# Delta rule of a linear-attention layer: the steps of projection, state walk and routes placed by a table, squares of keys and queries made in another way

## The chip, the cores and the metric

One core of one Trainium2 chip runs the whole program. The core has five engines that each work through a row of instructions of their own: TensorE (PE, with its weight loads as PEld), VectorE (DVE), ScalarE (ACT), GpSimd (POOL) and SyncE (SP, which only starts transfers here). An engine runs ahead until an instruction waits for a semaphore that another engine raises. The metric is the device time of one execution in microseconds, and less is better. All times below are of one profiled execution, unless runs are named.

## The reference

Two layers work on x of 8 x 512 rows of 256 numbers. The first layer adds to x an attention by the gated delta rule and a tree-routed network; the second adds a linear attention and a block with a mixture of experts. The change lies in the delta rule, whose core is

```
beta  = sigmoid(x @ Wb) * 2.0
alpha = exp(-exp(A_log) * softplus(x @ Wa + dt_bias))
q = silu(conv(x @ Wq))   k = silu(conv(x @ Wk))   v = silu(conv(x @ Wv))   # causal, 4 taps
q = q / max(|q|, 1e-6)   k = k / max(|k|, 1e-6)                            # per head of 128
for t in range(512):
    state = alpha * (state - beta * (state k) k^T) + beta * v k^T
    out_t = state q
out = out * rsqrt(mean(out^2) + 1e-5) * o_norm_w * silu(x @ Wg)
return out @ Wo
```

with 8 heads, keys of 128 and values of 64 numbers. The routes of the tree network (three trees of depth 8 that read the same normalized x) are found beside it: every row walks down eight nodes, is ranked by its leaf, and is written to the place of its rank.

## The kernel before, in words

**Calls.** The delta rule (class Delta) is computed in 16 calls: 8 batches by 2 groups of 4 heads. A call holds 512 rows in four tiles of 128. Within a tile the recurrence is turned into products with the inverse of a triangular matrix. The four tiles of a call are inverted two at a time, so that a call has two inversions (`pair` 0 and 1), and 32 of them follow one another.

**An inversion** has 30 places. Four are the setup: products of the gates and of keys with keys and queries on TensorE (L649 to L676), exponentials on ScalarE (L689, with a table load), the matrices M and D on VectorE (L706, L711). Two more copy the diagonal blocks (Mc, L794 on ScalarE, L853 on VectorE), put a unit matrix under them (`copy_predicated` L861) and split the result into X (L839 on ScalarE, and VectorE). Then come five levels of four places each. In a level TensorE transposes Xc (L738) and forms T (L747), ScalarE copies the transposed tile (L802) and T as TB in four parts (L809), TensorE forms Z (L758), VectorE takes it by `copy_predicated` (L870), and ScalarE (L839) and VectorE split it for the next level. Four places at the end make the 64-blocks (L766 to L779, L820 to L829, L877 and L881). GpSimd clears blocks of X (L902) and copies the unit matrix into Xc (L905).

**The projection of the call ahead** (`project_*`) runs beside the two inversions of a call, in 50 steps of a counter u. Ten items, two of v and one for each k and q of four heads, go one after another: four products on TensorE (L523) into one of banks 6 and 7, the first tap of the convolution on ScalarE (L568), three taps on VectorE (L616), and Silu on ScalarE for two items at a time (L573, with table loads). An item's product waits until the taps of the item before the last have emptied its bank. Then two gate products (L532, both into bank 6) with Silu (L578), two transposes of v (L542) with copies (L583), and eight steps that turn keys and queries alternately: four transposes (L552) and, on ScalarE, four squares of 128x128 that also sum each row (L594). VectorE multiplies the turned keys with the decay (kdec, L622). At the end a chain on VectorE (L625 to L630) bounds and inverts the sums, ScalarE takes the root (L600), and GpSimd scales v (L643). GpSimd also weights the gate (L639).

**The state** (`state_*`) of a pair of tiles runs beside the inversion that follows: per tile three products on TensorE (S with q and k at L921 and L923, the R product at L930, the state and output products at L937 and L939) with seven operations on VectorE between them (L957 to L974). After the second pair the output is squared (POOL L1016), summed (DVE L979 to L981), rooted (ACT L999), scaled (DVE L987) and gated (POOL L1021).

**The routes** (class Routes) give 155 steps a tree, for three trees in turn: four rounds of 23 steps in which TensorE makes the logits (L1183) and VectorE takes them (L1209) and walks the tree, 28 steps of ranking, and 27 of seating, in which GpSimd runs groups of indirect transfers (L1362 and L1369).

**What sets the order.** Each engine's row is written by the same function, `walk`: it goes through the inversion place by place and lets the other three lists advance by rates, `last` and `here` (state of the pair before) at 0.5 or 0.64, `ahead` (projection) at 0.67, 0.8 or 1.34, `beside` (routes) at 0.62 steps a place. What is left over at the end of a call is run there. Since the same counts hold on every engine, a step's products, copies and taps stand a fixed number of steps apart (ITEM, ITEM + 1, ITEM + 2), and where that puts them in a level is a result of the rates.

## Time and profile before

| | us |
|---|---|
| runs | 4325.43, 4329.7, 4336.67 |
| median | 4329.7 |
| profiled execution | 4315.32 |
| its span | 4313.3 |
| TensorE busy | 3343.8 (78%) |
| VectorE busy | 2223.1 (52%) |
| ScalarE busy | 1718.1 (40%) |
| GpSimd busy | 730.8 (17%) |

The span is the time from the first to the last instruction in the trace; the shares are of the span. They are means over stages with different limits: the program first normalizes x, then runs the delta rule with the routes, then the tree networks and the second layer. The page has the span also in 40 equal slices, in which each digit is the busy share in tenths and PEclk the TensorE clock that was granted, in tenths of full speed:

```profile
PE   4588887888887788887377777316659999999998
DVE  5456676566667556675134533704433444544444
ACT  1455665665566566663022211002113433323331
POOL 0000012510002500012412310142310110101110
PEclk9989998898998899985588988658778999999999
```

A slice is 107.8 us, so that the delta rule, which ends near 2096 us, fills about the first nineteen.

### The profile page before, as it was taken

Reading aid. Unit: us, or ns where it says so; the run is one execution under the profiler, and the core shown is the slowest. Engines: PE = TensorE matmul, PEld = TensorE weight load, DVE = VectorE, ACT = ScalarE, POOL = GpSimd, SP = SyncE. Lnnn points to the kernel's source line nnn. Section 1 sums busy time; section 2 is a strip of 40 time slices with the busy share of each in tenths; the row PEclk is TensorE's granted clock in tenths of the full one; section 3 lists DMA queues with packets and bytes.
Section 4 is the critical chain, followed back from the end, with each engine's and each line's share of the span. In section 5 each row is a group of like instructions: output and inputs, shape, how many; then the busy total and the mean of one; then the engine's idle time right before and its main releaser. Section 6 shows DMA issues by size and latency. Waiting matters only on the chain. (4 is left out here: it accounts for less than half of the span.)

```text
span 4313.3 us, 62556 instructions
## 1 busy us (share of the span) xinstructions
PE 3343.8 (78%) x23196; PEld 2332.8 (54%) x23196; DVE 2223.1 (52%) x4914; ACT 1718.1 (40%) x4163; POOL 730.8 (17%) x724
## 2 busy tenths in 40 slices
PE   4588887888887788887377777316659999999998
PEld 4356655666665566656266655215534555555554
DVE  5456676566667556675134533704433444544444
ACT  1455665665566566663022211002113433323331
POOL 0000012510002500012412310142310110101110
PEclk9989998898998899985588988658778999999999
DMA  4200001400001400001378834257640000000000
GB/s 134 90 16 16 21 7 35 152 21 16 11 11 36 151 16 21 16 7 47 130 248 268 268 129 140 68 181 246 219 156 16 20 25 25 11 20 21 20 16 15
DMA packets 230107, 330.71 MB, mean 77 GB/s; under 512 B 34353, under 2 KB 154801, under 8 KB 229425
## 3 DMA queue, kind: packets, MB, share of 16 engines
q1 hardware_dynamic: 188080, 234.29, 17.0%
q0 software_dynamic: 22528, 67.26, 4.3%
q10 hardware_dynamic: 19200, 25.17, 1.6%
q8 instruction: 189, 3.10, 0.3%
q14 instruction: 110, 0.89, 0.1%
HBM read 224.68 MB, written 101.97 MB: 76 GB/s over the span
## 5 line engine op out<-in xcount | busy, mean ns | idle before, releaser
L523 PE MATMUL banks<-s_d_xT,s_w_qkvg 128*128 128x512 f32 x640 | 357.6, 687 | 25.0 <-DMA s_d_xT<-xnT 18.1
L2320 ACT ACTIVATE s_g_pT<-banks 128x1536 f32<-128x1536 f32 (+1 forms) x96 | 152.9, 1592 | 447.6 <-PE banks L2208 447.6
L616 DVE SCALAR_TENSOR_TENSOR s_d_kq<-banks,s_conv_w,s_d_kq 128x511 f32<-128x511 f32 (+2 forms) x384 | 286.3, 747 | 46.6 <-ACT s_d_kq L568 36.0
L2284 DVE TENSOR_REDUCE s_g_nmax<-banks 128x4 f32<-128x512 f32 (+3 forms) x128 | 188.0, 1489 | 191.5 <-PE banks L2192 191.5
L2633 PE MATMUL banks<-s_m_we,s_m_tT 128*128 128x512 f32 x512 | 233.9, 602 | 3.5 <-DVE s_m_x L2696 3.2
L839 ACT ACTIVATE s_d_X<-s_d_Xc 32x256 f32<-32x256 f32 x320 | 131.9, 412 | 253.4 <-DVE s_d_Xc L870 182.7
L1561 PE MATMUL banks<-s_q_xsT,s_q_w 128*128 x1008 | 169.1, 294 | 66.7 <-DMA s_q_w<-w12p 49.0
L1561 PEld LDWEIGHTS banks<-s_q_xsT,s_q_w 128*128 128x128 f32 x1008 | 160.2, 206 | 98.6 <-issue 85.0
L1471 PE MATMUL banks<-c_ident,s_q_xs 128*128 128x128 f32 x256 | 46.4, 327 | 209.2 <-DMA s_q_xs<-xs 201.3
L523 PEld LDWEIGHTS banks<-s_d_xT,s_w_qkvg 128*128 128x128 f32 x640 | 126.3, 217 | 143.3 <-issue 127.3
L809 ACT ACTIVATE s_d_TB<-banks 32x256 f32<-32x256 f32 x512 | 190.1, 371 | 14.8 <-PE banks L747 10.2
L1587 ACT ACTIVATE s_q_hT<-banks,s_q_w 128x128 f32<-128x128 f32 x252 | 92.3, 367 | 259.6 <-PE banks L1561 254.0
L1362 POOL DMA_INDIRECT s_r_work<-b,s_r_leafi x128 | 128.4, 1003 | 353.0 <-DVE s_r_leafi L1288 278.4
L1638 POOL DMA_INDIRECT tree<-s_q_acc,s_q_toki x128 | 124.5, 972 | 357.8 <-DVE s_q_acc L1621 325.2
L706 DVE SCALAR_TENSOR_TENSOR s_d_M<-banks,s_d_kinds,s_d_E 128x128 f32<-128x128 f32 x256 | 78.1, 346 | 192.7 <-ACT s_d_E L689 134.8
L1611 DVE SCALAR_TENSOR_TENSOR s_q_hm<-s_q_lrow,s_q_w,s_q_hT 128x128 f32<-128x128 f32 x252 | 88.2, 351 | 160.4 <-ACT s_q_hT L1587 146.4
L758 PE MATMUL banks<-s_d_TB,s_d_XT 128*32 128x128 f32 x2304 | 116.5, 308 | 65.2 <-ACT s_d_TB L809 63.8
L1572 PE MATMUL banks<-s_q_w,s_q_hm 128*128 128x256 f32 x504 | 163.1, 408 | 2.6 <-DVE s_q_hm L1611 2.4
L568 ACT ACTIVATE s_d_kq<-banks,s_conv_w 128x512 f32<-128x512 f32 x128 | 87.9, 686 | 180.7 <-PE banks L523 180.0
L1183 PE MATMUL banks<-s_r_nw,s_r_xT 128*128 128x256 f32 x512 | 132.8, 410 | 31.3 <-DMA s_r_xT<-yT 28.7
L1471 PEld LDWEIGHTS banks<-c_ident,s_q_xs 128*128 128x128 f32 x256 | 35.6, 169 | 215.2 <-issue 185.6
L2633 PEld LDWEIGHTS banks<-s_m_we,s_m_tT 128*128 128x128 f32 x512 | 93.4, 191 | 106.5 <-issue 98.8
(367 smaller groups left out, 7835.8 us busy)
## 6 DMA issues: line engine op xcount, KB each, us to landing
s_q_w<-w12p SPq DMA_DIRECT2D x252, 257.0 KB, 4.0
s_q_xs<-xs SPq DMA_DIRECT2D x32, 516.0 KB, 5.3
s_q_acc<-xs SPq DMA_DIRECT2D x32, 512.0 KB, 4.3
s_r_xT<-xfT SPq DMA_DIRECT2D x12, 1024.0 KB, 6.6
s_r_work<-xf SPq DMA_DIRECT2D x24, 512.0 KB, 3.8
og<-s_d_o SPq DMA_DIRECT2D x16, 512.0 KB, 3.0
s_b_og<-og SPq DMA_DIRECT2D x8, 1024.0 KB, 9.2
s_x_in<-x SPq DMA_DIRECT2D x8, 512.0 KB, 4.7
```

Of the source, the lines that this page charges most:

```text
L523: ins = e.matmul(bk[6 + j % 2][:], w[:, par, c, self.COL[what] + h * P:self.COL[what] + (h + 1) * P], xT[:, c, :], start=(c == 0), stop=(c ...
L616: e.scalar_tensor_tensor(d[:, a:], bk[6 + j % 2][:, 0:SEQ - a], cw[:, par, k0 + 3 - a:k0 + 4 - a], d[:, a:], ALU.mult, ALU.add).then_inc(s ...
L809: ins = e.activation(TB[r, :, :, h, :].rearrange("p c b n -> p (c b) n"), bk[0][r, 0:256].rearrange("p (a n) -> p a n", n=32), ACT.Copy)
L839: ins = e.activation(self.block(self.X, b, b), self.Xc[32 * b:32 * b + 32], ACT.Copy)
L1183: ins = e.matmul(self.banks[u % NB][:, (t % 2) * LEAVES:(t % 2) * LEAVES + LEAVES], self.xT[:, c, t * P:(t + 1) * P], self.nw[:, c, :], st ...
L1362: e.indirect_dma_start(self.xr[c % 2][:, t, BIAS:ROW], None, D["b2"], index(self.leafi, 4 * c + t)).then_inc(self.biased[c % 2], 16)
L1561: ins = e.matmul(bk[Q % 3][:, 0:P], self.w12[j][:, c * P:(c + 1) * P], self.xsT[F % 2][:, c, ds(at[Q], P)], start=(c == 0), stop=(c == 1))
L1572: e.matmul(bk[3 + q % 3][:, 0:DIM], self.hm[q % 4][:], self.w12[q % self.U][:, 258:], start=True, stop=True).then_inc(self.output, 1)
L1638: e.indirect_dma_start(D[f"tree{F}"], bass.IndirectOffsetOnAxis(self.toki[F % 2][:, t:t + 1].bitcast(U32), 0), self.acc[:, t * DIM:(t + 1) ...
L2284: e.tensor_reduce(self.nmax[:, t, :].rearrange("p (k d) -> p k d", k=4)[:, :, 16], psum[:, 0:4, a:a + (t + 1) * P], AX.X, ALU.max, negate= ...
L2320: e.activation(self.pT[c][:], psum[:, 0:4, 0:self.COLUMNS[c]], ACT.Exp).then_inc(self.exped, 1)
L2633: ins = e.matmul(bk[q][:], tT[:, c, t * P:(t + 1) * P], self.we[:, c, (2 * half + q) * 512:(2 * half + q + 1) * 512], start=(c == 0), stop ...
```

## The change

**Order.** The rates go. `walk` reads three tables that say for each of the 30 places of an inversion how many steps of state, projection and routes stand behind it: `WALKS` (one for the state of a first pair, one for that of a second), `PROJECTION` and `ROUTES`. In them A is the place after T of each level (6, 10, ... 26), B the place after TB, C the place after Z, and D the place after the split. The projection now has three steps at place 5, three at each B and one at each D, so that an item, which takes three steps, has its product, its first tap and its three taps at fixed places of a level. The projection has 56 steps; items, gates, v and keys begin at steps 0, 29, 35 and 41.

**Gates.** The two gate products go into banks 6 and 7 instead of both into 6, each behind the taps of the item that had the bank. The transfer of x for the next batch moves from the first step of a batch's projection to a late step of the one before.

**Squares of keys.** ScalarE squares the turned keys of a tile in one instruction of 128x512 (new L600) and VectorE sums the four heads (`tensor_reduce`, new L631). The product with the decay, one instruction of VectorE, becomes four scaled copies on ScalarE (new L604).

**Sums of queries.** The queries are no longer transposed. GpSimd squares q of a head (128x512, new L657) and TensorE multiplies the four tiles of it with a column of ones (new L564), which gives the sums in bank 6, where VectorE reads them.

**Two small moves.** The unit matrix is copied into Xc by ScalarE (new L809) instead of GpSimd, and the state is cleared by VectorE (new L976) instead of GpSimd.

```diff
-    STEPS, ITEM, GATE, VALUE, TURN = 50, 2, 22, 26, 30
+    STEPS, ITEM, GATE, VALUE, TURN = 56, 0, 29, 35, 41
+    A, B, C, D = (tuple(range(6 + k, 30, 4)) for k in range(4))
+    PROJECTION = {5: 3} | dict.fromkeys(B, 3) | dict.fromkeys(D, 1)
+    WALKS = ({3: 1, 5: 1} | dict.fromkeys(A[1:], 1) | dict.fromkeys(C[:5], 1), {3: 1, 5: 1, 27: 1, 28: 1, 29: 4} | dict.fromkeys(A[1:], 1) | dict.fromkeys(C[:5], 1))
+    ROUTES = {3: 1, 5: 1} | dict.fromkeys(A, 1) | dict.fromkeys(D, 1) | {29: 2}
...
-        j = (u - first) // 2
-        return j if (u - first) % 2 == 0 and 0 <= j < count else None
+        j = (u - first) // 3
+        return j if (u - first) % 3 == 0 and 0 <= j < count else None
...
-                if q == 0:
-                    e.wait_ge(self.tap, 3 * (10 * n + 9))
-                else:
-                    e.wait_ge(self.gate_made, 2 * n + 1)
+                e.wait_ge(self.tap, 3 * (10 * n + 9 + q))
...
-                    ins = e.transpose(bk[7 - k][:, h * P:(h + 1) * P], kq[:, h, k, t * P:(t + 1) * P], g.ident[:])
-                ins.then_inc((self.k_turned, self.q_turned)[k], 1)
+                    ins = e.transpose(bk[7][:, h * P:(h + 1) * P], kq[:, h, 0, t * P:(t + 1) * P], g.ident[:])
+                ins.then_inc(self.k_turned, 1)
+            h = self.at(u, self.TURN, H)
+            if h is not None:
+                if h == 0:
+                    e.wait_ge(self.v_made, 2 * n + 1)
+                e.wait_ge(self.q_squared, 4 * n + h + 1)
+                for t in range(TPB):
+                    ins = e.matmul(bk[6][:, t * H + h:t * H + h + 1], self.square[:, 1].rearrange("p h n -> p (h n)")[:, t * P:(t + 1) * P], g.ones[:, 0:1], start=True, stop=True)
+                ins.then_inc(self.q_summed, 1)
...
-                    ins = e.activation(self.square[:, k, h, :], bk[7 - k][:, h * P:(h + 1) * P], ACT.Square, accum_out=self.sums[:, k, H * t + h:H * t + h + 1])
-                ins.then_inc(squared, 1)
+                e.activation(self.square[:, 0], bk[7][:].rearrange("p (h n) -> p h n", h=H), ACT.Square).then_inc(self.k_squared, 1)
+                for h in range(H):
+                    ins = e.activation(self.kdec[par][:, t, h, :], bk[7][:, h * P:(h + 1) * P], ACT.Copy, scale=self.kd[par][:, 5, t, h:h + 1])
+                ins.then_inc(self.kdec_made, 1)
...
-                e.tensor_tensor(self.kdec[par][:, t], bk[7][:].rearrange("p (h n) -> p h n", h=H), self.kd[par][:, 5, t, :, None].broadcast_to((P, H, P)), ALU.mult).then_inc(self.kdec_made, 1)
+                e.tensor_reduce(self.sums[:, H * t:H * t + H], self.square[:, 0], AX.X, ALU.add).then_inc(self.k_summed, 1)
...
+            h = self.at(u, self.TURN - 2, H)
+            if h is not None:
+                q = self.kq[n % 3][:, h, 1, :]
+                e.tensor_tensor(self.square[:, 1].rearrange("p h n -> p (h n)"), q, q, ALU.mult).then_inc(self.q_squared, 1)
...
+        e.activation(Xc[:], self.g.eye[:, None, :].broadcast_to((P, 2 * H, 32)), ACT.Copy).then_inc(self.eye_set, 1)
...
-        e.tensor_copy(self.Xc[:], self.g.eye[:, None, :].broadcast_to((P, 2 * H, 32))).then_inc(self.eye_set, 1)
...
-            side_by_side((next(main) for _ in range(6)), (last, 0.5), (ahead, 0.67))
-            side_by_side(main, (last, 0.64), (ahead, 0.8), (beside, 0.62))
...
+            for pair in range(2):
+                for k, _ in enumerate(invert(e, n, pair)):
+                    for steps, places in ((last, self.WALKS[1 - pair]), (ahead, self.PROJECTION), (beside, self.ROUTES)):
+                        for _ in range(places.get(k, 0)):
+                            next(steps, None)
+                finish(last)
+                last = state(e, n, pair)
+            finish(ahead)
```

How that stands in the engines' rows is shown at three places. First ScalarE's row at the setup of the second inversion of the first call, before and then after; E0 and E1 are the exponentials of the two tiles, kq1 the keys and queries and gate1 the gate of the call ahead, Mc and X the blocks of the inversion.

```order
L689 ACT_TABLE_LOAD
L689 ACTIVATE s_d_E0<-banks,s_d_kinds0 128x128 x4
L573 ACT_TABLE_LOAD
L573 ACTIVATE s_d_kq1<-s_d_kq1 128x512 x2
L578 ACTIVATE s_d_gate1<-banks 128x512
L689 ACT_TABLE_LOAD
L689 ACTIVATE s_d_E1<-banks,s_d_kinds0 128x128 x4
L578 ACT_TABLE_LOAD
L578 ACTIVATE s_d_gate1<-banks 128x512
L583 ACTIVATE s_d_v1<-banks 128x512
L794 ACTIVATE s_d_Mc<-s_d_M 32x256 x2
```

```order
L809 ACTIVATE s_d_Xc<-c_eye 128x256
L707 ACT_TABLE_LOAD
L707 ACTIVATE s_d_E0<-banks,s_d_kinds0 128x128 x4
L707 ACTIVATE s_d_E1<-banks,s_d_kinds0 128x128 x4
L816 ACTIVATE s_d_Mc<-s_d_M 32x256 x2
L861 ACTIVATE s_d_X<-s_d_Xc 32x8x32 x2
L580 ACTIVATE s_d_kq1<-banks,s_conv_w 128x512
L824 ACTIVATE s_d_XT<-banks 128x256
L831 ACTIVATE s_d_TB<-banks 32x8x32 x4
L585 ACT_TABLE_LOAD
L585 ACTIVATE s_d_kq1<-s_d_kq1 128x512 x2
L590 ACTIVATE s_d_gate1<-banks 128x512
```

Silu and both gates moved from between and behind the exponentials to behind the TB copies of the first level, with the two table loads around them; a first tap (L580) stands between split and transposed copy.

Second, TensorE's row at the fourth level of the second inversion of the second call, before and then after; Xc is what is transposed, L747 (new L765) forms T, L758 (new L776) forms Z, and kq2 is of the call ahead.

```order
L738 MATMUL banks<-c_ident,s_d_Xc 128x128 x2
L747 MATMUL banks<-s_d_X,s_d_Mc 32x128 x8
L552 MATMUL banks<-c_ident,s_d_kq2 128x128 x4
L921 MATMUL banks<-s_d_S,s_d_kq1 128x64 x4
L923 MATMUL banks<-s_d_S,s_d_kq1 128x64 x4
L758 MATMUL banks<-s_d_TB,s_d_XT 32x128 x8
L552 MATMUL banks<-c_ident,s_d_kq2 128x128 x4
```

```order
L941 MATMUL banks<-s_d_S,s_d_kq1 128x64 x4
L943 MATMUL banks<-s_d_S,s_d_kq1 128x64 x4
L556 MATMUL banks<-c_ident,s_d_kq2 128x128 x4
L564 MATMUL banks<-c_ones,s_d_square 128x1 x4
L756 MATMUL banks<-c_ident,s_d_Xc 128x128 x2
L765 MATMUL banks<-s_d_X,s_d_Mc 32x128 x8
L556 MATMUL banks<-c_ident,s_d_kq2 128x128 x4
L564 MATMUL banks<-c_ones,s_d_square 128x1 x4
L776 MATMUL banks<-s_d_TB,s_d_XT 32x128 x8
```

The state's first products moved from between T and Z to ahead of the level's transposes; the turn of a key tile stays between T and Z, and the sums of a head of queries stand behind it.

Third, GpSimd's row where the rows of the first tree are seated, before and then after; L639 (new L650) weights the gate, L657 is a square of the queries, L643 (new L661) scales v, and L1362 and L1369 (new L1380 and L1387) are indirect transfers.

```order
L639 TENSOR_TENSOR s_d_gate1<-s_d_gate1,c_L0_attn_o_norm_w 128x1024
L1009 MEMSET s_d_S 128x256
L1362 DMA s_r0_work<-b2,s_r0_leafi 128x256 x8
L1369 DMA xs0<-s_r0_work,s_r0_posi 4096x514 x4
L1362 DMA s_r0_work<-b2,s_r0_leafi 128x256 x4
L1369 DMA xs0<-s_r0_work,s_r0_posi 4096x514 x4
L1362 DMA s_r0_work<-b2,s_r0_leafi 128x256 x4
L1369 DMA xs0<-s_r0_work,s_r0_posi 4096x514 x4
L643 TENSOR_TENSOR s_d_v1<-s_d_v1,s_d_norm 128x1024
```

```order
L650 TENSOR_TENSOR s_d_gate1<-s_d_gate1,c_L0_attn_o_norm_w 128x1024
L1380 DMA s_r0_work<-b2,s_r0_leafi 128x256 x4
L1387 DMA xs0<-s_r0_work,s_r0_posi 4096x514 x4
L657 TENSOR_TENSOR s_d_square<-s_d_kq2 128x512
L1380 DMA s_r0_work<-b2,s_r0_leafi 128x256 x4
L1387 DMA xs0<-s_r0_work,s_r0_posi 4096x514 x4
L657 TENSOR_TENSOR s_d_square<-s_d_kq2 128x512 x3
L1380 DMA s_r0_work<-b2,s_r0_leafi 128x256 x4
L1387 DMA xs0<-s_r0_work,s_r0_posi 4096x514 x4
```

The squares came into the row, the first and the second of them each behind a group of eight indirect transfers; the memset of the state left it.

## Rows read from the trace of the kernel before

**Rows 1.** Stretches: us, then busy us (instructions) by engine, PEclk, DMA share, GB/s
```profile
142.00:197.00 55.00, 30.27 (x95) 14.66 (x96) 24.16 (x33) 22.13 (x74) 2.36 (x1) 1.00 0.28 96
197.00:2060.00 1863.00, 1531.71 (x12383) 1122.02 (x12381) 1172.56 (x2542) 1098.86 (x3073) 316.05 (x327) 0.87 0.11 36
```

**Rows 2.** Last product of an inversion, line 779: ns min/median/max, first and last start
```profile
L779 PE MATMUL banks<-s_d_Pf,s_d_E x512: 218/218/366, 254.6 to 2059.7; 64*64 64x64 f32 x171
```

**Rows 3.** Stretches: a quiet second inversion, and the last inversion
```profile
1200.30:1247.60 47.30, 38.15 (x383) 31.21 (x382) 24.12 (x67) 36.71 (x125) 2.77 (x3) 0.89 0.06 16
2006.90:2060.00 53.10, 43.01 (x333) 35.02 (x332) 23.56 (x59) 20.71 (x51) 24.74 (x26) 0.58 0.37 121
```

**Rows 4.** Timeline of VectorE in that second inversion: start us, us, instruction [idle before]
```profile
1215.28 0.45 DVE L861 COPY_PREDICATED s_d_Xc<-c_mask,s_d_XT 128x256 f32<-128x256 uint32 x1
...
1226.49 0.45 DVE L870 COPY_PREDICATED s_d_Xc<-c_mask,banks 128x256 f32<-128x256 uint32 x1 [1.89 <-PE banks L758]
...
1231.61 0.44 DVE L870 COPY_PREDICATED s_d_Xc<-c_mask,banks 128x256 f32<-128x256 uint32 x1 [2.61 <-PE banks L758]
```

**Rows 5.** Timeline of ScalarE in its setup
```profile
1201.83 1.28 ACT L689 ACT_TABLE_LOAD   x1 [3.81 <-PE banks L662]
...
1204.28 1.28 ACT L573 ACT_TABLE_LOAD   x1
...
1207.22 1.28 ACT L689 ACT_TABLE_LOAD   x1
```

**Rows 6.** Groups by line, 225 to 2000 us: busy us, mean ns, idle before
```profile
L594 ACT ACTIVATE s_d_square<-banks 128x128 f32<-128x128 f32 x480 | 126.1, 272 | 8.8 <-PE banks L552 6.2
...
L1183 PE MATMUL banks<-s_r_nw,s_r_xT 128*128 128x256 f32 x384 | 97.2, 398 | 2.5 <-DVE s_r_work L1209 2.5
...
L689 ACT ACT_TABLE_LOAD x45 | 57.7, 1283 | 122.4 <-PE banks L662 122.1
...
L1016 POOL TENSOR_TENSOR s_d_o<-s_d_o 128x1024 f32<-128x1024 f32 x15 | 29.8, 1989 | 579.6 <-DVE s_d_o L974 579.6
...
L957 DVE TENSOR_TENSOR s_d_R<-banks,s_d_kinds 128x256 f32<-128x256 f32 x60 | 25.3, 422 | 28.7 <-PE banks L923 27.6
```

**Rows 7.** Timeline of TensorE, ScalarE and VectorE in two later inversions
```profile
973.33 0.66 PE L552 MATMUL banks<-c_ident,s_d_kq 128*128 128x128 f32 x4
...
1047.41 0.69 ACT L568 ACTIVATE s_d_kq<-banks,s_conv_w 128x512 f32<-128x512 f32 x1 [0.34 <-PE banks L523]
...
1048.00 1.14 ACT L573 ACTIVATE s_d_kq<-s_d_kq 128x512 f32<-128x512 f32 x2
...
1048.72 1.98 PE L523 MATMUL banks<-s_d_xT,s_w_qkvg 128*128 128x512 f32 x4
...
1049.33 0.83 ACT L839 ACTIVATE s_d_X<-s_d_Xc 32x256 f32<-32x256 f32 x2 [0.20 <-DVE s_d_Xc L870]
...
1049.94 2.31 DVE L616 SCALAR_TENSOR_TENSOR s_d_kq<-banks,s_conv_w,s_d_kq 128x511 f32<-128x511 f32 x3
...
1051.42 1.10 PE L937 MATMUL banks<-s_d_U,s_d_kdec 128*128 128x64 f32 x8
1051.59 1.52 ACT L809 ACTIVATE s_d_TB<-banks 32x256 f32<-32x256 f32 x4
```

**Rows 8.** Timeline of GpSimd and VectorE near 960 us
```profile
960.44 2.35 POOL L639 TENSOR_TENSOR s_d_gate<-s_d_gate,c_L_attn_o_norm_w 128x1024 f32<-128x1024 f32 x1 [12.81 <-ACT s_d_gate L578]
...
961.11 2.37 DVE L853 COPY s_d_Mc<-s_d_M 32x256 f32<-32x256 f32 x2
```

**Rows 9.** A step of the routes on VectorE, and its waits in all: us, times, longest
```profile
342.99 0.69 DVE L1209 SCALAR_TENSOR_TENSOR s_r_work<-banks,s_r_nb 128x512 f32<-128x512 f32 x1 [8.76 <-PE banks L1183]
...
DVE s_r_work L1209 <- PE banks L1183: 105.0, 44, 8.8
```

**Rows 10.** Timeline of GpSimd while the first tree is seated
```profile
756.12 0.99 POOL L1362 DMA_INDIRECT s_r_work<-b,s_r_leafi  x1 [2.24 <-DMA xs<-s_r_work,s_r_posi]
...
768.17 0.99 POOL L1362 DMA_INDIRECT s_r_work<-b,s_r_leafi  x1 [2.15 <-DVE s_r_work L1335]
```

More of the change, by code:

```diff
@@ L449, in __init__ @@
         self.vT = sb("d_vT", [P, 2, SEQ])
-        self.square, self.sums = sb("d_square", [P, 2, H, P]), sb("d_sums", [P, 2, TPB * H])
+        self.square, self.sums = sb("d_square", [P, 2, H, P]), sb("d_sums", [P, TPB * H])
         self.norm, self.inv2, self.eq = sb("d_norm", [P, TPB * H]), sb("d_inv2", [P, TPB * H]), two("eq", [P, TPB * H])
@@ L520, in project_tensor @@
                 elif n:
-                    e.wait_ge((self.q_squared, self.kdec_made)[j], 4 * n)
+                    e.wait_ge((self.scaled, self.kdec_made)[j], 4 * n)
                 for c in range(KC):
@@ L577, in project_scalar @@
                 e.wait_ge(self.gated, 2 * n + q + 1)
-                e.activation(self.sgw[par][:, 2 * q:2 * q + 2, :], bk[6][:].rearrange("p (t n) -> p t n", t=2), ACT.Silu).then_inc(self.gate_made, 1)
+                e.activation(self.sgw[par][:, 2 * q:2 * q + 2, :], bk[6 + q][:].rearrange("p (t n) -> p t n", t=2), ACT.Silu).then_inc(self.gate_made, 1)
             if r is not None:
@@ L582, in project_scalar @@
                 e.wait_ge(self.v_turned, 2 * n + r + 1)
[L583 removed]
+                e.activation(self.v[par][:, 2 * r:2 * r + 2], bk[6 + r][:].rearrange("p (t h n) -> p t h n", t=2, h=H), ACT.Copy).then_inc(self.v_made, 1)
             if t is not None:
[L585 to L590 removed]
+                e.wait_ge(self.k_turned, 4 * n + t + 1)
                 if 4 * n + t:
[L592 removed]
+                    e.wait_ge(self.k_summed, 4 * n + t)
+                e.activation(self.square[:, 0], bk[7][:].rearrange("p (h n) -> p h n", h=H), ACT.Square).then_inc(self.k_squared, 1)
+                if t == 0:
+                    e.wait_ge(self.kd_in[par], 16 * (n // 2 + 1))
                 for h in range(H):
[L594 to L596 removed]
+                    ins = e.activation(self.kdec[par][:, t, h, :], bk[7][:, h * P:(h + 1) * P], ACT.Copy, scale=self.kd[par][:, 5, t, h:h + 1])
+                ins.then_inc(self.kdec_made, 1)
+            if u == self.TURN + 13:
                 if n:
@@ L599, in project_scalar @@
                 e.wait_ge(self.scaled, 4 * n + 1)
-                e.activation(self.norm[:], self.sums[:, 0], ACT.Sqrt).then_inc(self.norm_root, 1)
+                e.activation(self.norm[:], self.sums[:], ACT.Sqrt).then_inc(self.norm_root, 1)
             yield
@@ L606, in project_vector @@
         for u in range(self.STEPS):
-            j, t = self.at(u, self.ITEM + 2, 10), self.at(u, self.TURN + 2, 2 * TPB)
+            j, t = self.at(u, self.ITEM + 2, 10), self.at(u, self.TURN + 2, TPB)
             if j is not None:
@@ L951, in state_vector @@
         flat = lambda t: t[:].rearrange("p t h v -> p (t h) v")
+        if pair == 0:
+            if n:
+                e.wait_ge(me, 28 * n)
+                e.wait_ge(self.QS, 4 * n)
+            e.memset(S[:], 0.0).then_inc(self.S_zero, 1)
         for t in (2 * pair, 2 * pair + 1):
@@ L1005, in state_gpsimd @@
         par = n % 2
-        if pair == 0:
-            if n:
-                e.wait_ge(self.stepped, 28 * n)
-            e.memset(self.S[:], 0.0).then_inc(self.S_zero, 1)
         for _ in range(12):
@@ L1048, in walk @@
             ahead = project(e, n + 1) if n + 1 < self.CALLS else iter(())
-            main, here = invert(e, n, 0), state(e, n, 0)
-            side_by_side((next(main) for _ in range(6)), (last, 0.5), (ahead, 0.67))
-            side_by_side(main, (last, 0.64), (ahead, 0.8), (beside, 0.62))
-            finish(last)
-            main = invert(e, n, 1)
-            side_by_side((next(main) for _ in range(6)), (ahead, 1.34))
-            side_by_side(main, (here, 0.5), (ahead, 0.8), (beside, 0.62))
-            finish(here, ahead)
-            last = state(e, n, 1)
+            for pair in range(2):
[6 more added lines that the diff above has]
+            finish(ahead)
         finish(last)
```

63 lines of the change are left out of this document (29 added, 34 removed).

## The prediction, made before the changed kernel had run

> **What bounds the kernel now.** I read the stretches first: the delta rule with its first projection fills 142 to 2096 us of the span, and the change touches nothing behind it. In the 1863 us of its 16 calls TensorE is busy 1532, VectorE 1173 and ScalarE 1099 us [rows 1]: no engine is full, so the stage is set by a chain that walks over three of them, and by what stands in their queues ahead of it. The last instruction of an inversion (L779) is issued first near 254.6 and last near 2059.7 us, 31 inversions apart: 58.2 us for an inversion, 116.4 for a call of two [rows 2]. Then the links of the chain. A level runs from one copy_predicated (L870) to the next, and in a quiet inversion that is 5.1 us [rows 4]: two splits on ScalarE 0.83 and four TB copies 1.52 [rows 7], the copy 0.45, the rest T and Z on TensorE and hand-over. A quiet second inversion of a call takes 47.3 us [rows 3], of which 15.0 lie between the first product at 1200.3 and L861 at 1215.28 [rows 4], since ScalarE loads tables three times there: Exp, Silu, Exp [rows 5]. Last, what makes others longer: an inversion of 58.2 us on average cannot be the quiet chain. In the first of a call VectorE holds three taps of an item (2.31 us) ahead of the copy, and a step of the routes there can wait for a product that TensorE has far back in its own row: 8.76 us at 343 us, 105.0 us in 44 waits in all [rows 7, 9].
>
> **The change part by part.** I walk along the new order of the four engines with these durations, at full clock, without the routes, and add those after.
>
> *Prices.* An item of the projection is 1.9 us on TensorE (L523 x4, 1.98 modelled), 0.69 plus half of 1.14 on ScalarE, 2.31 on VectorE; a half of a state step on TensorE 1.0 (L937, 1.10 modelled); four transposes 0.66 [rows 7]. Each of VectorE's state operations is 0.42 [rows 6]. New operations: four products with one column for the sums lie between the four transposes (0.66) and the eight passes of L937 (1.10), I take 0.9, nearest to L937, since the weights are as large. Squares of 128x512 at once on ScalarE and four scaled copies: the 128x128 activation is 272 ns as one of a row [rows 6], so the four copies are 1.1; the square lies between one of those and L568's 0.69, I take 0.6. The square of 128x512 on GpSimd lies between 0 and the 1989 ns of twice its size; I take 1.0. VectorE's sum of 128x512 lies between 0.42 for half the size [rows 6] and 0.77, a tap of that size; I take 0.65, nearer the tap. Copy of the unit matrix on ScalarE: at most 0.69, I take 0.4, hidden while ScalarE waits for the first product (3.8 us idle at 1201.83 [rows 5]); memset of the state on VectorE 0.2.
>
> *First inversion.* Setup 10.4 us: from the 15.0 above go the 4.2 that two loads, Silu and a gate take between the exponentials (1204.28 to 1208.5 [rows 5]) and 1.8 of a gate product (as large as an item, 1.98) behind which TensorE's last products stand, which leaves 9.0; and the closing chain of the projection (sum, maximum, Sqrt load) keeps ScalarE 1.4 longer. Level 1: the split 1.1, four state operations 1.6 and the taps of two items 2 x 2.3 are in VectorE's row ahead of the copy: 7.4. Level 2: ScalarE has split 1.3, table load 1.28, Silu of two 1.14, transposed copy 0.4, TB 1.52, tap 0.69, and VectorE's three taps follow only then: 8.9. Level 3 hides its item: 4.8. Level 4: a late split and taps after TB: 7.7. End: level 5, 64-block, one more item: 11.2. Sum 50.4.
>
> *Second inversion.* Setup 12.9, against 15.0 now: the same 6.0 go, but Sqrt of the last outputs and two items' taps at the end of the inversion before hold ScalarE and VectorE 3.9 longer. Level 1: TensorE's second gate product waits for the taps of the last item, which stand behind the four state operations, and Z stands behind it: 7.7. Levels 2 and 3: 4.7 and 5.2. Level 4 is the weak place: the transposes of the second key tile and the sums (0.66 and 0.9) are in TensorE's row between T and Z, and they wait until ScalarE has squared and copied the first tile, which it does after TB (1.7); with 3.6 of state, transposes and sums ahead of T it comes to 9.9 instead of 5.1. End: two key tiles more on ScalarE: 11.6. Sum 52.0. So of the 16 query transposes a call that go, nothing is gained: 4 x 0.66 out, 4 x 0.9 in, on TensorE.
>
> *Routes and clock.* A call has 30 places for the routes, as many as it has steps now. TensorE's part is 97.2 us in 15 calls [rows 6], 6.5 a call; I put 4.3 of it on the path. The first of VectorE's steps is 0.69 [rows 9], most are shorter; at some 7 of the 30 places VectorE is what the chain waits for (level 1, level 4, both setups), at 0.45: 3.2. The 105 us of waiting go down to little, as both rows now have such a step at the same place. The granted clock of the 16 calls is 0.87 [rows 1], between TensorE's levels 1.2 and 2.4 GHz, and 0.58 in the last inversion, which has no projection [rows 3]: where TensorE idles long it falls. The new first inversion leaves TensorE no gap of 2 us, the second three; I add 4.0. A call: 50.4 + 52.0 + 4.3 + 3.2 + 4.0 = 113.9, against 116.4: 2.5 less, 38 in 15 calls. In the last call, without projection, only the order of state and routes counts: 5 less. The opening projection alone (55 us [rows 1]): as much serial work before as after, 0.
>
> *GpSimd.* Its row has the four squares where before it had nothing that TensorE needs at once. While a tree's rows are seated, eight indirect DMAs stand between its other steps: one group begins at 756.12, the next at 768.17, 12 us behind it [rows 10]. The first and second square of a call come behind such a group; the row is then some 4 to 9 us late for the sums, three times: 22 us more. In other calls a square of 1.0 fits into a level.
> A product of GpSimd over 2.35 us at 960.44 holds two short copies of VectorE that began at 961.11: they take 2.37 [rows 8], where two products over as many columns take 0.84 [rows 6]. The Trainium skill, "SBUF — State Buffer", section Who interferes with whom, states the rule behind it: the two engines share one port pair, held whole by whoever comes first, and a fast copy waits its turn. The trace agrees (the 2.37 us); it speaks against the change, by up to 4 x 1.0 us a call, 62 in all, if each square met a split.
> I take 5 us for such meetings, since the squares cover 4 of 114 us and the splits under 0.84 of a level.
>
> *Sum.* -38 - 5 + 0 + 22 + 5 = -16 us. The profiled execution took 4315.3 (span 4313.3), 14.4 less than the median 4329.7 of the runs; taken to that: 4329.7 - 16 = 4314.
>
> **The rivals.** *The filling works better than I add up.* Routes and clock took the difference between 116.4 and the quiet chain; if TensorE stays at 2.4 GHz and the routes lie wholly in gaps, of 11.5 us added some 5.5 go: 15 x 5.5 = 83, and the time is 4231. For it: 105 us of waits with one cause that the new order removes [rows 9], and the 0.58 where nothing fills. Against it: TensorE's work in the first inversion is then 47 of 50 us.
> *GpSimd's row decides (slower).* Seven of the groups of eight DMAs stand ahead of a square in the three seatings. I let most of each lie beside other work; if the row is late by more than the 36 us that lie between an inversion's start and the first sum, each costs nearly its full 12: 7 x 11 = 77 instead of 22, and with 15 us for the held copies 65 more: 4379. For it: the seating holds GpSimd for 9 x 12 = 108 us, nearly a whole call, already now [rows 10], and the squares come on top. Against: the groups wait for data too, so some slack is there.
> *It only moves waits.* Level 4 of the second inversion and its level 1 (7.4 over the quiet chain) eat what the first gains, routes as dear as now: 4330.
>
> **How the numbers follow.** Forecast 4314, chance 0.34; its own range 4275 to 4355. Better filling 4231: 0.30. GpSimd 4379: 0.24. Only moved 4330: 0.12. A difference under 0.3% (13 us) cannot be told from none. Faster by more: all of the second, half of the first (0.18), for 4314 lies 3 us inside that bound: 0.48. Slower by more: the third, a seventh of the first (0.05), a few of the last (0.02): 0.31. Within: 0.21. The unknown prices (sums 0.66 to 1.10, squares 0 to 1.99, sum on VectorE 0.42 to 0.77) are worth 16 x 4 x 0.5 = 32 us either way at most. The range takes in both outer cases less a little: 4225 to 4395.
>
> **What would show it.** Right: 15 second loads of Exp gone (45 to about 31) and 15 of Silu; VectorE's waits for the routes' products well under 105 us; the fourth level of second inversions near 10 us and the first near 8, the setup shorter than 15.0; ScalarE's group of 128x128 squares replaced by 64 squares and 256 copies; in the seatings, TensorE's sums waiting for GpSimd. Wrong: second inversions near 47 us at best (then the waits in levels 1 and 4 are not there), first ones still near 64, or sums that wait for GpSimd in every call.

## Result: 2.5% slower

The changed kernel takes 4429.8 us (median of 10 runs, 4412.0 to 4440.7) against 4323.0 for the kernel before: a ratio of 1.0248, 95% interval 1.0223 to 1.0273. Forecast were 4314, a little faster, and a range of 4225 to 4395. Its profiled execution took 4425.5 us, with a span of 4423.8, 110.5 more than before. The slices of its page, then the stretch of the calls, the last product of an inversion, and the groups that the change made (line, engine, operation, xcount | busy us, mean ns | idle before):

```profile
PE   4588888788888888887767768507458999999998
...
DVE  5355666455577555575324444614333344544444
...
ACT  1454554544555545554312222002113333334331
...
POOL 0001112411112510113302220052310110111110
...
PEclk6777877787887888887578889759779899999999
```

```profile
197.00:2060.00 1863.00, 1563.35 (x11774) 1157.87 (x11774) 1124.82 (x2441) 966.06 (x2242) 339.86 (x313) 0.82 0.10 33
...
L797 PE MATMUL banks<-s_d_Pf,s_d_E x512: 217/218/363, 250.8 to 2206.5; 64*64 64x64 f32 x171
```

```profile
L564 PE MATMUL banks<-c_ones,s_d_square 128*128 128x1 f32 x448 | 85.0, 311 | 13.0 <-POOL s_d_square L657 13.0
...
L604 ACT ACTIVATE s_d_kdec<-banks,s_d_kinds 128x128 f32<-128x128 f32 x224 | 63.7, 371 | 0.7
...
L657 POOL TENSOR_TENSOR s_d_square<-s_d_kq 128x512 f32<-128x512 f32 x56 | 60.2, 1075 | 294.5 <-PE banks L564 294.4
...
L631 DVE TENSOR_REDUCE s_d_sums<-s_d_square 128x4 f32<-128x512 f32 x56 | 38.3, 683 | 64.2 <-ACT s_d_square L600 64.2
...
L707 ACT ACT_TABLE_LOAD x28 | 35.9, 1283 | 24.9 <-PE banks L680 24.4
...
L600 ACT ACTIVATE s_d_square<-banks 128x512 f32<-128x512 f32 x56 | 33.4, 597 | 22.1 <-PE banks L556 16.1 <-DVE s_d_sums L631 4.6
```

(2206.5 - 250.8) / 31 = 63.1 us an inversion, where 58.2 stood before [rows 2]. In the same stretch of 1863 us TensorE got through 11,774 products instead of 12,383, at a granted clock of 0.82 instead of 0.87 [rows 1]. The distances between the first products of the setups tell the two inversions apart, and they went opposite ways. From here on "low share" is the part of a stretch in which the clock rows show 1.2 GHz, the lower of the two levels.

| mean of 15 calls | first inversion, us | low share | second, us | low share |
|---|---|---|---|---|
| before | 64.9 | 0.20 | 52.0 | 0.24 |
| after | 56.7 | 0.13 | 69.6 | 0.57 |

That is 9.35 us a call, 140 in 15, and 7 in the last call. 36 come back behind the last inversion, of which experiment 6 tells more.

One second inversion shows both troubles. First its two halves and the end of the second (columns as in [rows 1]), then what lies around the fall of its clock, then the timeline of its fourth level:

```profile
251.90:283.10 31.20, 26.03 (x206) 19.57 (x206) 17.16 (x50) 19.25 (x43) 3.35 (x2) 0.85 0.15 52
...
283.10:316.00 32.90, 28.97 (x204) 26.49 (x204) 11.32 (x24) 13.39 (x38) 3.12 (x3) 0.50 0.00 1
...
297.70:316.00 18.30, 17.90 (x130) 16.64 (x130) 7.37 (x14) 8.95 (x26) 1.05 (x2) 0.50 0.00 1
```

```profile
269.30:273.90 4.60, 2.44 (x30) 1.80 (x30) 1.71 (x6) 4.48 (x11) 1.58 (x1) 1.00 0.88 316
274.00:318.30 44.30, 39.72 (x284) 35.17 (x285) 15.85 (x37) 18.62 (x49) 4.78 (x5) 0.50 0.01 3
318.40:332.00 13.60, 11.02 (x71) 8.24 (x70) 12.20 (x29) 8.04 (x21) 3.44 (x3) 1.00 0.00 1
```

```profile
282.98 0.45 DVE L892 COPY_PREDICATED s_d_Xc<-c_mask,banks 128x256 f32<-128x256 uint32 x1 [3.25 <-PE banks L776]
...
286.31 1.06 PE L556 MATMUL banks<-c_ident,s_d_kq 128*128 128x128 f32 x4
...
287.16 1.71 PE L564 MATMUL banks<-c_ones,s_d_square 128*128 128x1 f32 x8
...
288.73 0.67 PE L756 MATMUL banks<-c_ident,s_d_Xc 128*128 128x128 f32 x2
...
290.47 1.53 ACT L831 ACTIVATE s_d_TB<-banks 32x256 f32<-32x256 f32 x4 [0.66 <-PE banks L765]
...
292.65 1.14 ACT L604 ACTIVATE s_d_kdec<-banks,s_d_kinds 128x128 f32<-128x128 f32 x4
...
293.94 1.09 PE L556 MATMUL banks<-c_ident,s_d_kq 128*128 128x128 f32 x4 [3.53 <-ACT s_d_kdec L604]
...
294.82 1.71 PE L564 MATMUL banks<-c_ones,s_d_square 128*128 128x1 f32 x8
...
296.46 1.08 PE L776 MATMUL banks<-s_d_TB,s_d_XT 128*32 128x128 f32 x16
...
297.60 0.44 DVE L892 COPY_PREDICATED s_d_Xc<-c_mask,banks 128x256 f32<-128x256 uint32 x1 [4.19 <-PE banks L776]
```

The level takes 14.6 us from copy to copy. The forecast's picture is there: turn and sums stand ahead of the level's transposes, and again between T and Z, where TensorE waits 3.53 us for the scaled copies. What is not there is the clock: in the last stretch TensorE is busy for 17.90 of 18.30 us and is granted 1.2 GHz throughout. Four transposes (0.66 us in [rows 7]) take 1.09, a group of sums 1.71. The clock did not fall there: it fell at 274.0, in level 2, behind 4.6 us of which TensorE was busy for 2.44, and came back only at 318.3, in the setup of the next inversion.

### The profile page after: what moved, and what is told of

It is laid out like the page before. It is cut to its first block and busy times, and to the rows that moved or that the text cites. A ratio compares the mean times of both kernels' runs of the same rounds, so it can differ in the third digit from the quotient of the medians.

```text
span 4423.8 us, 62367 instructions
## 1 busy us (share of the span) xinstructions
PE 3496.9 (79%) x23452; PEld 2468.9 (56%) x23452; DVE 2222.1 (50%) x4930; ACT 1642.1 (37%) x3447; POOL 784.8 (18%) x740
## 5 line engine op out<-in xcount | busy, mean ns | idle before, releaser
L1380 POOL DMA_INDIRECT s_r_work<-b,s_r_leafi x128 | 128.7, 1005 | 344.3 <-DVE s_r_leafi L1306 278.9
L1201 PE MATMUL banks<-s_r_nw,s_r_xT 128*128 128x256 f32 x512 | 145.6, 439 | 47.9 <-DMA s_r_xT<-yT 28.7
L776 PE MATMUL banks<-s_d_TB,s_d_XT 128*32 128x128 f32 x2304 | 126.9, 326 | 57.4 <-ACT s_d_TB L831 55.0
L892 DVE COPY_PREDICATED s_d_Xc<-c_mask,banks 128x256 f32<-128x256 uint32 x128 | 56.2, 439 | 205.9 <-PE banks L776 203.5
L776 PEld LDWEIGHTS banks<-s_d_TB,s_d_XT 128*32 128x32 f32 x2304 | 71.6, 125 | 142.6 <-ACT s_d_TB L831 99.1
L1201 PEld LDWEIGHTS banks<-s_r_nw,s_r_xT 128*128 128x128 f32 x512 | 109.2, 222 | 73.6 <-DVE s_r_work L1227 23.0
```

Source lines behind the costliest of these rows:

```text
L776: ins = e.matmul(bk[2][32 * b:32 * b + 32, c * P:(c + 1) * P], XT[:, c, 32 * b:32 * b + 32], TB[:, c, b if l < 5 else b - 1].rearrange("p ...
L1201: ins = e.matmul(self.banks[u % NB][:, (t % 2) * LEAVES:(t % 2) * LEAVES + LEAVES], self.xT[:, c, t * P:(t + 1) * P], self.nw[:, c, :], st ...
L1380: e.indirect_dma_start(self.xr[c % 2][:, t, BIAS:ROW], None, D["b2"], index(self.leafi, 4 * c + t)).then_inc(self.biased[c % 2], 16)
```

## Experiments

All ratios are to the kernel before, on the same chip. Its medians beside the experiments are 4321.8 to 4329.6 us, so that the times of two experiments can be some 8 us apart for that alone. Edits are shown by their main lines, with "..." for what is left out.

**1. Which part costs: the sums or the tables.** Four kernels. `e1_wide`: the changed kernel with idle products behind each group of sums.

```diff
+                for t in range(TPB):
+                    ins = e.matmul(bk[6][:, 128:256], self.square[:, 1].rearrange("p h n -> p (h n)")[:, t * P:(t + 1) * P], g.ident[:], start=True, stop=True)
```

> The changed kernel with four more products of 128 columns on TensorE behind each step of sums; nobody reads what they write. Clock theory (the second inversions are long because TensorE, left with one-column sums where before it turned queries, is granted 1.2 GHz from the third level on): the added work of 16 x 0.66 us at full clock, 2.6 a call and 40 us in all by itself, raises the granted clock of the last levels from about 0.6 to over 0.8 and the kernel gets faster than the changed one, 4390 us or less. Queue theory (what stands in TensorE's row between T and Z costs its own time and its waits, whatever the clock): 40 to 80 us slower than the changed kernel, 4470 or more.

Measured 4465.6 us, ratio 1.0315 (1.0253 to 1.0378): 36 slower than the changed kernel and 4 under what the queue theory asked for, which is within the interval. The low share of second inversions fell from 0.57 to 0.46, but their mean rose from 69.6 to 72.4 us: the added products stand between T and Z too. The clock theory's time was missed, and the run says little about the other, since it adds work at the same place.

`e2_qturn`: queries turned and squared as the keys are, nothing of them on GpSimd.

```diff
+                for h in range(H):
+                    ins = e.transpose(bk[6][:, h * P:(h + 1) * P], kq[:, h, 1, t * P:(t + 1) * P], g.ident[:])
+                ins.then_inc(self.q_turned, 1)
...
+                e.activation(self.square[:, 1], bk[6][:].rearrange("p (h n) -> p h n", h=H), ACT.Square).then_inc(self.q_squared, 1)
...
+                e.tensor_reduce(self.qsums[:, H * t:H * t + H], self.square[:, 1], AX.X, ALU.add).then_inc(self.q_summed, 1)
```

> The changed kernel with its queries treated as its keys: four transposes a tile on TensorE into bank 6, one square of 128x512 on ScalarE, one sum on VectorE; no squares on GpSimd, no one-column sums. The tables of places stay. Clock theory: the clock in the last three levels of second inversions is back near that of the kernel before (0.9), second inversions fall from 69 us to 60 or less, total 4290 to 4360. Queue theory: ScalarE and VectorE get 0.6 and 0.7 us more per tile in the same levels, TensorE as many products as it loses; second inversions stay over 66 us and only the waits for GpSimd in three calls go, 4400 to 4440.

4350.0 us, 1.0050 (1.0020 to 1.0080). Second inversions 63.3 us, low share 0.45. The time is in the clock theory's range, the second inversions are 3 us over it: something else is long there.

`e3_qsum`: the kernel before with the squares on GpSimd and the one-column sums alone, under the old rates.

```diff
-                    ins = e.transpose(bk[7 - k][:, h * P:(h + 1) * P], kq[:, h, k, t * P:(t + 1) * P], g.ident[:])
+                    e.wait_ge(self.q_squared, 4 * n + h + 1)
+                    for t in range(TPB):
+                        ins = e.matmul(bk[6][:, t * H + h:t * H + h + 1], self.square[:, 1].rearrange("p h n -> p (h n)")[:, t * P:(t + 1) * P], g.ones[:, 0:1], start=True, stop=True)
...
+                e.tensor_tensor(self.square[:, 1].rearrange("p h n -> p (h n)"), q, q, ALU.mult).then_inc(self.q_squared, 1)
```

> The kernel before, with its old order by rates, and one part of the change alone: queries squared on GpSimd and summed by one-column products on TensorE. Clock theory: the second inversions lose the clock in their levels and go from 52 us to 58 or more, total 4400 to 4450. Queue theory (the order by tables is what costs): nothing on TensorE's path changes, ScalarE is freed of 16 x 0.48 us a call, total 4290 to 4330. Theory of GpSimd's row: 20 to 40 us slower, all in the three calls in which a tree is seated.

4500.9 us, 1.0396 (1.0346 to 1.0445), more than any theory asked for. Second inversions 62.7 us, low share 0.62. The sums alone cost more than the whole change.

`e4_rates`: the changed kernel under rates.

```diff
+            side_by_side((next(main) for _ in range(6)), (last, 0.5), (ahead, 0.75))
+            side_by_side(main, (last, 0.64), (ahead, 0.9), (beside, 0.62))
...
+            side_by_side((next(main) for _ in range(6)), (ahead, 1.5))
+            side_by_side(main, (here, 0.5), (ahead, 0.9), (beside, 0.62))
```

> The changed kernel with its new squares, sums and gates, but laid out by the rates of the kernel before (0.75 and 0.9 in the first, 1.5 and 0.9 steps a place in the second inversion, for 56 steps instead of 50). Clock theory: the sums are the same, so the clock of second inversions stays low and the total over 4390. Queue theory (the tables cost): the total falls back to 4300 to 4350.

4488.0 us, 1.0353 (1.0309 to 1.0397). With the tables the same work takes 4429.8: the tables gain 58 us, and the theory that they cost falls. Most of the gain is not in the inversions: under these rates 17 steps of the routes are left over behind the last one, which costs 52 us there (experiment 6). In the traces 15 calls take 1919.7 us with rates and 1894.5 with tables, 25 less; first inversions get 10.4 us shorter by the tables and second ones 8.7 longer.

**2. The sums' clock or the sums' work.** Each product of the sums streams 124 columns of ones, offset by a column per head, so that head h's sum is left in column h of its tile, where VectorE reads it. Weights, number of products and places stay.

```diff
-                    ins = e.matmul(bk[6][:, t * H + h:t * H + h + 1], self.square[:, 1].rearrange("p h n -> p (h n)")[:, t * P:(t + 1) * P], g.ones[:, 0:1], start=True, stop=True)
+                    ins = e.matmul(bk[6][:, t * P + h:t * P + h + 124], self.square[:, 1].rearrange("p h n -> p (h n)")[:, t * P:(t + 1) * P], g.ones[:, 0:124], start=True, stop=True)
```

`e6_widesum` does this to the changed kernel, `e7_bef_widesum` to `e3_qsum`.

> The changed kernel; each product of the sums streams 124 columns of ones instead of one, with the same weights and the same number of products, so that a sum stands in 124 columns of which VectorE reads one. Clock theory (products that load weights and stream one column keep TensorE busy and yet let the granted clock fall to 1.2 GHz): the low share of second inversions falls from 0.57 to 0.45 or less, as with turned queries, second inversions from 69.6 to 66 us or less, total 4340 to 4390. Theory that the sums cost by their own work: more columns make the 16 steps dearer, 0.2 us or more each, 4430 to 4480.

> The kernel before with the query sums on GpSimd and TensorE, as in the run that took 4500.9 us, but with 124 columns a product instead of one. Clock theory: low share of second inversions back from 0.62 to 0.35 or less, second inversions from 63 to 56 us or less, total 4400 or less. Theory that the waits for GpSimd's squares or the weight loads made that run slow: as slow or slower, 4490 or more.

4350.5 us (1.0071, 1.0037 to 1.0105) instead of 4429.8; 4368.5 us (1.0118, 1.0061 to 1.0175) instead of 4500.9. The same second inversion of `e3_qsum` and of `e7_bef_widesum` as stretches, then the line of the sums in each (ns min/median/max):

```profile
1299.70:1361.50 61.80, 53.74 (x398) 45.56 (x396) 26.43 (x67) 32.54 (x93) 9.24 (x10) 0.65 0.05 12
```

```profile
1221.00:1270.50 49.50, 39.99 (x398) 33.51 (x396) 26.57 (x67) 32.63 (x93) 6.87 (x7) 0.90 0.06 15
```

```profile
L559 PE MATMUL banks<-c_ones,s_d_square x512: 211/352/374, 188.2 to 2125.7; 128*128 128x1 f32 x171
```

```profile
L559 PE MATMUL banks<-c_ones,s_d_square x512: 269/275/576, 187.9 to 1991.7; 128*128 128x124 f32 x171
```

398 products in both; with more columns to stream TensorE is busy 14 us less, at a granted clock of 0.90 instead of 0.65, and even the wide products take less at their median, 275 against 352 ns, since most of them have the higher clock; at that clock a product of one column takes 250. The theory that the sums cost by their own work falls. In the changed kernel this is worth 79 us; second inversions go from 69.6 to 64.1, low share 0.35. TensorE's waits for GpSimd's squares are not what changed: 16.6 us in 4 waits and 17.1 in 6.

**3. What else the second inversions hold.** `e8_qturn_rates` is `e2_qturn` under the rates of `e4_rates` (the two edits shown there together); `e5_hybrid` is `e2_qturn` with the tables in first inversions only.

```diff
+            main = invert(e, n, 1)
+            side_by_side((next(main) for _ in range(6)), (ahead, 1.34))
+            side_by_side(main, (here, 0.5), (ahead, 0.95), (beside, 0.62))
```

> The new squares of keys and turned queries (no sums on TensorE, no squares on GpSimd), laid out by the rates of the kernel before. Beside the run with tables (4350.0 us) it tells what the tables do alone. Theory that the tables help: slower than 4350, near 4390, since first inversions go back from 58 to 65 us or so. Theory that the tables hurt because they pile waits into level 1 and level 4 of second inversions: 4330 or less, second inversions under 56 us.

> Turned queries and new squares of keys; the first inversion of a call by the tables, the second by rates as before (1.34 and 0.95 steps of the projection a place). If first and second inversions are each as their order makes them: 58 + 54 = 112 us a call, total 4230 to 4290, faster than both kernels. If what one inversion gains by an order the next has to pay (work is only moved): 4330 or more.

4423.5 us (1.0223, 1.0174 to 1.0272): the tables gain 73 us on it, of which some 52 are again the routes left over behind the last inversion. The hybrid takes 4232.3 us (0.9795, 0.9768 to 0.9823), faster than both kernels: 56.0 and 59.0 us an inversion, so that the tables are good in first inversions and poor in second ones, whose levels 1 and 4 fall from 10.7 and 11.5 us in `e2_qturn` to 6.8 and 6.7. `e10_hybrid2` moves steps from the setup of second inversions into their levels.

```diff
-            side_by_side((next(main) for _ in range(6)), (ahead, 1.34))
-            side_by_side(main, (here, 0.5), (ahead, 0.95), (beside, 0.62))
+            side_by_side((next(main) for _ in range(6)), (ahead, 0.67))
+            side_by_side(main, (here, 0.5), (ahead, 1.2), (beside, 0.63))
```

> The run with tables in first and rates in second inversions (4232.3 us) with fewer steps of the projection in the setup of the second (0.67 instead of 1.34) and more in its levels (1.2 instead of 0.95), and routes at 0.63 there. Theory that the setup of 15.5 us is made by the items that stand among its products: setup near 13, 4200 to 4225. Rival, that the same items then stand in the levels: 4235 to 4270.

4360.2 us (1.0080, 1.0050 to 1.0110): 128 slower than the hybrid, beyond what either theory allowed. The setup lost 0.8 us and level 1 gained 3.8; why the rest grew was not pursued.

**4. The memset.** In the changed kernel TensorE waits for VectorE's memset of the state (waits in all: us, times, longest), and an item, a gate product and the transposes of level 1 stand behind that wait:

```profile
DVE s_r_work L1227 <- PE banks L1201: 94.8, 41, 8.5
...
PE banks L556 <- ACT s_d_kdec L604: 56.1, 28, 3.5
...
PE banks L941 <- DVE s_d_S L976: 44.8, 16, 5.9
...
PE banks L564 <- POOL s_d_square L657: 16.6, 4, 4.9
```

In VectorE's row the memset stands behind all the operations of the setup that make M and D. `e9_clear_early` is `e6_widesum` with it moved behind the last use of the state before.

```diff
+            if t == 3 and n + 1 < self.CALLS:
+                e.wait_ge(me, 28 * (n + 1))
+                e.wait_ge(self.QS, 4 * (n + 1))
+                e.memset(S[:], 0.0).then_inc(self.S_zero, 1)
```

> The changed kernel with sums of 124 columns (4350.5 us), and the state of the next call cleared by VectorE right behind its last use, not at the fourth place of the next second inversion. Theory that the moved memset keeps TensorE waiting there (44.8 us in 16 waits ahead of an item, a gate product and the transposes of level 1): setup and level 1 of second inversions get 2 to 3 us shorter together, 4305 to 4325. Rival, that ScalarE's taps and VectorE's row end that level anyway: under 10 us, 4340 to 4355.

4297.5 us (0.9939, 0.9911 to 0.9967), 53 less than without, more than asked for. Setup and level 1 lose 2.2 us a call; levels 2 and 3 lose 1.5 more as the low share of the whole inversion falls from 0.35 to 0.28.

**5. Level 4.** `e12_turns` is `e9_clear_early` with key turns and sums every four steps of the projection, a level apart.

```diff
-    STEPS, ITEM, GATE, VALUE, TURN = 56, 0, 29, 35, 41
+    STEPS, ITEM, GATE, VALUE, TURN = 56, 0, 29, 33, 38
...
-            j, t = self.at(u, self.ITEM + 2, 10), self.at(u, self.TURN + 2, TPB)
+            j, t = self.at(u, self.ITEM + 2, 10), self.at(u, self.TURN + 2, TPB, 4)
```

> The changed kernel with sums of 124 columns and the state cleared early (4297.5 us), and the turns of keys one level apart (every four steps instead of three, from step 38; v from 33), so that on TensorE one turn and one group of sums stands between T and Z of each of levels 3, 4, 5 and the end, and never waits there for the scaled copies of the turn before. Theory that level 4 of second inversions (13.7 us) is that wait: level 4 falls to 7 or less, the levels beside it gain 1 at most, 4190 to 4230. Rival, that TensorE is the bound there and the turns cost the same wherever they stand: 4280 to 4310.

4193.5 us, ratio 0.9689 (0.9658 to 0.9720): the fastest kernel of this study. Level 4 falls from 13.7 to 6.2 us, second inversions from 60.0 to 53.8, low share 0.17. A level of it, in the timeline:

```profile
1510.44 0.44 DVE L892 COPY_PREDICATED s_d_Xc<-c_mask,banks 128x256 f32<-128x256 uint32 x1
...
1511.90 0.65 PE L765 MATMUL banks<-s_d_X,s_d_Mc 128*32 128x128 f32 x16
...
1512.48 0.66 PE L556 MATMUL banks<-c_ident,s_d_kq 128*128 128x128 f32 x4
...
1512.61 1.53 ACT L831 ACTIVATE s_d_TB<-banks 32x256 f32<-32x256 f32 x4 [0.23 <-PE banks L765]
...
1512.97 1.05 PE L564 MATMUL banks<-c_ones,s_d_square 128*128 128x124 f32 x8
...
1514.19 0.65 PE L776 MATMUL banks<-s_d_TB,s_d_XT 128*32 128x128 f32 x16 [0.16 <-ACT s_d_TB L831]
...
1514.78 1.14 ACT L604 ACTIVATE s_d_kdec<-banks,s_d_kinds 128x128 f32<-128x128 f32 x4
...
1515.39 0.43 DVE L892 COPY_PREDICATED s_d_Xc<-c_mask,banks 128x256 f32<-128x256 uint32 x1
```

From copy to copy 4.95 us with a turn and a group of sums in it. They lie in the 1.5 us in which ScalarE makes TB, and nothing waits for them.

**6. The tail.** Before, rates of 0.62 in 24 places give 14 steps an inversion, 448 of the 465 that three trees need: 17 run after the last inversion. The tables give 15. `e11_bef_063` changes the kernel before in one number.

```diff
-            side_by_side(main, (last, 0.64), (ahead, 0.8), (beside, 0.62))
+            side_by_side(main, (last, 0.64), (ahead, 0.8), (beside, 0.63))
...
-            side_by_side(main, (here, 0.5), (ahead, 0.8), (beside, 0.62))
+            side_by_side(main, (here, 0.5), (ahead, 0.8), (beside, 0.63))
```

> The kernel before with one number changed: routes at 0.63 steps a place instead of 0.62, which is 15 steps in the 24 places of an inversion instead of 14, 480 a launch for the 465 there are, so that no seating is left over behind the last inversion. Theory that the tail (91 us from the last inversion to the first product of the tree networks before, 39 us after the change) comes from these 17 steps left over: 4270 to 4300. Rival, that 32 more steps inside the calls cost what the tail gains: 4315 to 4335.

4295.2 us (0.9925, 0.9897 to 0.9953), 29 less. The first product of the tree networks in before, after and this run:

```profile
2151.11 1.94 PE L1471 MATMUL banks<-c_ident,s_q_xs 128*128 128x128 f32 x8 [66.51 <-DMA s_q_xs<-xs]
```

```profile
2245.86 1.94 PE L1489 MATMUL banks<-c_ident,s_q_xs 128*128 128x128 f32 x8 [15.83 <-DMA s_q_xs<-xs]
```

```profile
2124.11 1.94 PE L1471 MATMUL banks<-c_ident,s_q_xs 128*128 128x128 f32 x8 [15.54 <-DMA s_q_xs<-xs]
```

It comes 91, 39 and 40 us behind the start of the last copy of the last inversion (2059.9, 2206.9 and 2083.9). So the change gains 52 us there. `e11_bef_063` gains 51 there and ends its last inversion 24 us later. The profiled execution shows only 36 at its end; where the 16 went, in stages that the change doesn't touch, stays open.

## Why the prediction was wrong

**The step that failed most is the clock, 4.0 us a call.** I read it from gaps: the clock falls where TensorE idles long, and the new rows leave few gaps. The falls bear that out. In the 15 second inversions the clock falls 36 times after the change and 34 times before, and TensorE was busy for about half of the 5 us before a fall in both (0.55 and 0.51 in the mean). What I did not ask is how long it stays low: 17.6 us in the mean after the change, 6.0 before. The 15 low stretches of the changed kernel that hold groups of sums last 33.7 us, the 21 others 6.2. With 124 columns in the same sums there are 42 falls of 8.3 us. So what lengthened the low stretches is the one-column sums, while TensorE was busy, and not more idling. The price of a group of sums was taken at full clock, 0.9 us, and it is that there (eight starts 0.11 us apart), but 1.71 at 1.2 GHz; and all products around it became dear with it. By `e6_widesum` this is 79 us, about two thirds of the 116 between forecast and result.

One row could have warned, the last inversion of before, at 0.58 [rows 3], which I put down to idling. There the clock fell once and stayed low for 41 us although TensorE had work for most of them:

```profile
2016.90:2057.80 40.90, 33.58 (x275) 26.90 (x276) 17.99 (x41) 16.32 (x40) 15.31 (x16) 0.50 0.30 102
```

**The memset, priced at 0.2 us and put into no level, was 53 us** (`e9_clear_early`). I asked how long it takes, not what stands ahead of it in VectorE's row and what stands behind its waiter in TensorE's.

**Level 4 of second inversions was seen**, with its cause. 9.9 us was forecast. After the change it takes 10.9 to 11.3 in six calls, with a low share of 0.28 to 0.52 in that level, 14.6 in five that are at 1.2 GHz all through it, more in the other four, and 14.4 in the mean. It cost 104 us with what hangs on it (`e12_turns`). Level 1 there: 7.7 forecast, 10.6 measured, 8.9 without the wait for the memset. The largest miss of all is the end of second inversions, with two groups of sums in it: 11.6 forecast, 18.6 measured at a low share of 0.86, and 13.9 with 124 columns in the sums.

**First inversions** were forecast at 50.4 without routes and clock; 56.7 with them. Setup 10.4 against 10.6, level 2 8.9 against 8.4: right. The other parts come out 1.1 to 2.2 us over, with the routes in them. The prices of the squares on ScalarE (0.6 against 0.597), of the four copies (1.1 against 1.14 in the timeline), of VectorE's sum (0.65 against 0.683) and of GpSimd's square (1.0 against 1.075) were right too.

**GpSimd's row: 22 us forecast.** TensorE's products wait 16.6 us for squares in 4 waits, and level 4 is 22.8, 19.1 and 18.6 us in the three calls with a seating, against 14.6 in the five others at that clock: 17 us more. Right. First two squares of a seating, with the groups that wait for them:

```profile
798.24 1.05 POOL L657 TENSOR_TENSOR s_d_square<-s_d_kq 128x512 f32<-128x512 f32 x1
...
799.43 1.84 PE L564 MATMUL banks<-c_ones,s_d_square 128*128 128x1 f32 x8 [4.92 <-POOL s_d_square L657]
...
811.34 1.87 PE L564 MATMUL banks<-c_ones,s_d_square 128*128 128x1 f32 x8 [3.91 <-POOL s_d_square L657]
```

The rival built on this row lies on the right side for a wrong reason.

**Held copies: 5 us more forecast, less measured.** VectorE's split copies beyond their usual 0.28 us add up to 18.8 us before (19 of 384 copies of L853 and L889) and 2.4 after (6 of 384). That a product of GpSimd can hold copies of VectorE, as the rule of the Trainium skill in "SBUF — State Buffer", section Who interferes with whom, has it, is seen at [rows 8]; that the squares would meet the splits was wrong.

**Other signs.** The table loads of Exp fell from 47 to 32 in the whole trace: right. The waits for the routes' products should fall "well under" 105 us; they are 94.8: wrong, the same places on both engines don't suffice. That the routes end earlier, worth 52 us behind the last inversion, stands in no term of the sum, though 30 steps a call were counted.

Clock and memset are 132 us over the forecast and the tail 52 under it. The 36 that are left of the 116 were not split further; the gains of the runs depend on each other through the clock.

## What to carry to other kernels

Where a chain runs through TensorE, ask of a new product how many columns it streams, not only how long it takes. Here products that load 128x128 weights for one column kept the clock low for everything around them, once a wait had let it fall; filled up to 124 columns, a group of them cost 0.1 us more at the higher clock (1.05 against 0.95) and the kernel took 79 us less. Of a moved instruction, however short, list what stands ahead of it in its new row and what stands behind whoever waits for it. Side work between two links of a chain is free only if it fits into the time that another engine needs there and waits for nothing itself; counted steps that don't come out even leave a tail.

## What the runs showed of the hardware

TensorE at 98% busy (17.90 of 18.30 us) was granted 1.2 GHz for the whole stretch while its row held one-column sums and small products; with 124 columns in the same sums, the same 398 products of an inversion took 39.99 instead of 53.74 us of TensorE, at 0.90 instead of 0.65. The clock falls as often in second inversions of the changed kernel as before (36 and 34 times) but stays low for 17.6 instead of 6.0 us. The Trainium skill, "TensorE: Matmul & The Clock Gate", section What's actually happening, says that the clock follows how busy the engine has been. The falls agree: TensorE was busy for about half of the 5 us before one. By instructions in flight the low stretches disagree: busy for 53.74 of 61.80 us at 0.65, for 39.99 of 49.50 at 0.90. Part of the longer busy time is the low clock's own doing, since each product takes longer at it.
